# Fewer tables looked up by one-hot matmul for tiles 0 and 1, six more by gather: a recommendation tower on one core

## The chip, the core and the metric

The kernel runs on one core of a Trainium2 chip. The metric is the device time of one execution in microseconds; lower is better.

## The reference, cut to what matters

For each of 512 samples the reference takes one row of 128 floats from each of 26 tables, puts the sample's dense features ahead of them, forms all products of pairs among these 27 vectors, and sends the result through three dense layers.

```python
e = jnp.stack([tbl_0[ids[:, 0]], ..., tbl_25[ids[:, 25]]], axis=1)      # 512 x 26 x 128
combined = jnp.concatenate([dense[:, None, :], e], axis=1)              # 27 vectors a sample
interactions = jnp.einsum('bfd,bgd->bfg', combined, combined)
z = jnp.concatenate([dense, interactions[:, iu, ju]], axis=1)           # 128 + 351
h = jnp.concatenate([z, dense], axis=1)
h = jnp.maximum(h @ W_top1 + b_top1, 0.0)                               # 607 -> 512
h = jnp.maximum(h @ W_top2 + b_top2, 0.0)                               # 512 -> 256
y = h @ W_top3                                                          # 256 -> 1
```

Twelve of the tables have 1,000 rows. The others have 1,250, 12,500 or (one) 125,000 rows.

## The kernel before

The samples are four tiles of 128. The rows of the tables reach the chip in two ways.

**Gathers.** POOL issues one indirect DMA for each table and tile (L315): 128 rows of 512 bytes, one a partition. They are all issued from one loop, in order of tiles, with no wait behind the first. On PE a stage F turns up to four gathered tables (a group) from samples-by-features to features-by-samples with one transpose each (L448); ACT or DVE copies the result from the bank pA to xT (L209).

**Hot tables.** The twelve tables of 1,000 rows are "hot". They are taken two at a time (a duo, `Duo`), and each duo is done in 8 steps (a stage H). SP loads the tables in halves of four steps, 512 KB each, into a ring of five (L275), and with each duo the samples' ids, broadcast to all partitions (L267). ACT rounds a half to its high part (L332), DVE makes the low part from it (L377), and for each step DVE compares the ids with the row numbers (L386), which makes a one-hot matrix as wide as the duo has samples. PE then multiplies each of two tables' high and low parts by it (L435): four matmuls a step, summed in PSUM over the 8 steps. A duo's result is copied out by ACT (L197), or, where the two tables start at different tiles, in two copies by ACT and DVE (L201). `HOT` gives for each hot table the first tile for which it is looked up in this way; for earlier tiles it is gathered. Before, nine start at tile 0 and three at tile 2, so duos 0 to 3 are 1024 columns wide, duo 4 768 and duo 5 512; `COLD` then has 17, 17, 14 and 14 gathers for the tiles, 62 in all.

DVE and ACT run their stages in the order of the same schedule as PE. DVE's low part of half h stands in its order at step 4(h-2)+2, behind the one-hot matrix that is three steps ahead of PE: that of half 8 stands between the one-hots of steps 29 and 30 (L395 to L401). DVE thus reaches the one-hot of step 30 only when half 8 has landed and ACT has cast it.

**The rest of a tile.** G0 and G1 are the products of pairs, 64 samples each (L467: matmuls 32 rows wide and 28 columns, 64 a half); P transposes them (L479), Z turns them again (L492), and 1, 2 and 3 are the layers (L507, L518, L527). In a stage's name the number behind the colon is the tile: G1:3 is the second half of the products of tile 3, F2:3 the third group of gathered tables of tile 3. The order of all of it on PE is written out by hand: 40 steps H with the F stages that `BEHIND_STEP` puts behind some of them, then `PLAN`. The profile counts every matmul of 32-bit floats outside L435 as two, each with its own weight load.

Every engine works strictly in its order, and a wait holds back all that stands behind it. G0:0 waits for the duos that start at tile 0 (L456 to L458) and for the copies of all F stages of tile 0; each F waits for its gathers and a free bank.

Of the kernel before, what the change touches and what calls it, by code (L numbers as in the profile page):

```python
# [6 lines left out]
P = 128  # L7
# [6 lines left out]

HOT = tuple((f, 0) for f in (3, 5, 6, 10, 11, 12, 13, 16, 20)) + tuple((f, 2) for f in (21, 22, 25))
NH = len(HOT)
HROWS, HC = 1000, 8
ALWAYS = tuple(f for f in range(NS) if f not in [h for h, _ in HOT])  # L20
COLD = [ALWAYS + tuple(f for f, first in HOT[::-1] if first > t) for t in range(NT)]
PB = 4


SLOTS = (None,) + ALWAYS + tuple(f for f, _ in HOT[::-1])
COLD0 = 1
assert len(SLOTS) == NF and NH % 2 == 0 and list(HOT) == sorted(HOT, key=lambda h: h[1])


class Duo:  # L30


    def __init__(self, k):
        pair = HOT[2 * k:2 * k + 2][::-1]
        self.tables = tuple(f for f, _ in pair)
        self.first = tuple(first for _, first in pair)
        self.slot = NF - 2 - 2 * k
        self.col0 = tuple(P * first for first in self.first)
        self.width = tuple(B - c for c in self.col0)
        self.at = (0, self.width[0])  # L40
        self.cols = sum(self.width)
        self.copies = 1 if self.first[0] == self.first[1] else 2
        self.needed = min(self.first)
# [30 lines left out]

BEHIND_STEP = {9: "F0:0", 14: "F1:0", 19: "F2:0", 24: "F3:0", 26: "F4:0", 31: "F0:1", 36: "F1:1"}
PLAIN = 40
PLAN = ("H40 H41 H42 H43 F2:1 G0:0 G1:0 H44 H45 P:0 F3:1 H46 Z:0 H47 F4:1 1:0 G0:1 2:0 G1:1 3:0 "
        "F0:2 P:1 F1:2 Z:1 F2:2 1:1 F3:2 G0:2 2:1 G1:2 3:1 F0:3 P:2 F1:3 Z:2 F2:3 1:2 F3:3 "  # L80
        "G0:3 2:2 G1:3 3:2 P:3 Z:3 1:3 2:3 3:3")


def stages(words):
    for word in words.split():
        what, _, t = word.partition(":")
        yield what[0], int(t or 0), int(what[1:] or 0)


def schedule():  # L90
    for q in range(PLAIN):
        yield "H", 0, q
        yield from stages(BEHIND_STEP.get(q, ""))
    yield from stages(PLAN)


assert [n for w, _, n in schedule() if w == "H"] == list(range(STEPS))
ON_SCALAR = [(t, n) for words in BEHIND_STEP.values() for w, t, n in stages(words) if w == "F"]

# [501 lines left out]
```

## Time and profile before

| | us |
|---|---|
| median of three runs | 117.6 |
| lowest and highest | 117.05, 118.56 |
| the profiled execution | 118.04 |
| its span in the profile | 116.2 |
| PE busy (matmul) | 99.9, 86% of the span |
| PE busy (weight load) | 84.6, 73% |
| DVE busy | 59.4, 51% |
| ACT busy | 40.3, 35% |
| POOL busy | 63.4, 55% |

A row of a timeline or of the chain of waits begins with the start in us from the start of the span and a duration in us. Durations of single matmuls overlap, so the pace is read from the distance between starts, or from the chain, where each piece lasts until the next begins. Letters behind an arrow name what ended the engine's idle time; "issue" is idle time for which the profile shows nothing that the engine waited for. The granted clock of PE was 0.98 of full speed over the span; the stretches below are at full speed.

### The profile page before, as it was taken

The page shows a single profiled execution, that of the slowest core. Times are in us where ns is not written, and L with a number is a line of the kernel's source. Part 1 is how long each engine was busy: PE and PEld are TensorE (multiplying, and loading weights), DVE is VectorE, ACT ScalarE, POOL GpSimd, SP SyncE. Part 2 cuts the span into 40 slices and gives each one's busy share as a digit, 9 for nine tenths or more (in the row PEclk, how much of TensorE's full clock was granted, in tenths as well). Part 3 has the DMA queues.
Part 4 walks back from the last instruction along what each step waited for, and adds up shares of the span by engine and source line. Part 5 has one row for each costly group of instructions (what it writes and reads, how often), then busy time and mean ns, then how long its engine had stood idle before and what let it go on. Part 6 is the DMA issues. An engine that isn't in the chain of part 4 may idle for free.

```text
span 116.2 us, 3559 instructions
## 1 busy us (share of the span) xinstructions
PE 99.9 (86%) x1558; PEld 84.6 (73%) x1558; DVE 59.4 (51%) x107; ACT 40.3 (35%) x75; POOL 63.4 (55%) x69
## 2 busy tenths in 40 slices
PE   4957999999999969988898999579888898885992
PEld 4945778878888758767778889358787587863980
DVE  0019999999999499999233221223201332033020
ACT  5025357624830677820105313043211532123210
POOL 2777877777777777777777777777700000000000
PEclk9997699999999999999999999999999999999999
DMA  2999999999999952221512122112110000000000
GB/s 73 190 384 391 391 391 344 269 365 266 241 345 380 383 192 58 61 51 45 138 49 73 45 51 66 52 45 73 48 28 0 6 6 0 6 0 6 0 0 1
DMA packets 6049, 16.02 MB, mean 138 GB/s; under 512 B 1745, under 2 KB 2001, under 8 KB 5938
## 3 DMA queue, kind: packets, MB, share of 16 engines
q1 hardware_dynamic: 4050, 11.73, 31.1%
q0 software_dynamic: 1984, 4.07, 12.2%
q8 instruction: 12, 0.20, 0.7%
q14 instruction: 3, 0.02, 0.1%
HBM read 15.52 MB, written 0.00 MB: 134 GB/s over the span
## 4 chain that ended last, share of the span: by engine, by line
PE 70%; DVE 13%; issue 6%; DMA 5%; ACT 3%; SPq 1%; DVEq 0%
PE pGG L507 13%; PE pGG L435 13%; PE pGG L467 12%; PE pHH L435 8%; DVE onehot L386 8%; PE pZZ L518 7%; PE pZZ L435 6%; PE pA L448 5%; DMA tab<-in_hot_tab 5%; DVE tab_lo L377 3%; PE pA L479 2%; PE pZZ L492 2%; PE pZZ L527 2%; ACT xT L209 1%; DVE xT L201 1%
## 5 line engine op out<-in xcount | busy, mean ns | idle before, releaser
L315 POOL DMA_INDIRECT rows<-in_tbl,idx x62 | 62.6, 1009 | 20.0 <-issue 18.6
L386 DVE TENSOR_SCALAR onehot<-idb,row_of 128x1024 fp32r<-128x1024 int32 (+2 forms) x48 | 31.6, 710 | 0.0
L332 ACT CAST tab_hi<-tab 128x1024 fp32r<-128x1024 f32 (+2 forms) x14 | 13.0, 933 | 19.5 <-DMA tab<-in_hot_tab 18.3
L377 DVE TENSOR_TENSOR tab_lo<-tab,tab_hi 128x1024 fp32r<-128x1024 f32 (+2 forms) x14 | 14.9, 1066 | 9.0 <-ACT tab_hi L332 9.0
L467 PE MATMUL pGG<-xT 128*32 128x28 f32 x1024 | 13.8, 196 | 3.6 <-issue 1.3
L435 PE MATMUL pGG<-onehot,tab_hi 128*128 128x512 f32 x32 | 13.9, 435 | 3.0 <-DVE onehot L386 3.0
L467 PEld LDWEIGHTS pGG<-xT 128*32 128x32 f32 x1024 | 11.6, 109 | 6.2 <-issue 5.2
L507 PE MATMUL pGG<-zT,w 128*128 128x128 f32 x128 | 15.2, 277 | 0.9 <-ACT zT L243 0.6
L507 PEld LDWEIGHTS pGG<-zT,w 128*128 128x128 f32 x128 | 14.6, 192 | 1.8 <-ACT zT L243 1.4
L435 PE MATMUL pGG<-onehot,tab_lo 128*128 128x512 f32 x32 | 13.5, 422 | 0.0
L435 PE MATMUL pZZ<-onehot,tab_hi 128*128 128x512 f32 (+1 forms) x32 | 11.8, 380 | 0.2 <-DVE onehot L386 0.2
L448 PE MATMUL pA<-ident,rows 128*128 128x128 f32 x62 | 10.0, 277 | 1.9 <-issue 1.6
L435 PE MATMUL pZZ<-onehot,tab_lo 128*128 128x512 f32 (+1 forms) x32 | 11.5, 365 | 0.0
L435 PE MATMUL pHH<-onehot,tab_hi 128*128 128x512 f32 (+1 forms) x32 | 10.7, 349 | 0.4 <-DVE onehot L386 0.4
L209 ACT COPY xT<-pA 128x512 f32<-128x512 f32 (+1 forms) x12 | 7.8, 647 | 7.9 <-PE pA L448 7.9
L435 PEld LDWEIGHTS pGG<-onehot,tab_hi 128*128 128x128 f32 x32 | 6.5, 204 | 5.4 <-DVE tab_lo L377 3.5
L372 DVE TENSOR_SCALAR h<-pGG,sm 128x128 f32<-128x128 f32 x8 | 2.4, 347 | 15.4 <-PE pGG L507 15.4
L435 PE MATMUL pHH<-onehot,tab_lo 128*128 128x512 f32 (+1 forms) x32 | 10.3, 336 | 0.0
L448 PEld LDWEIGHTS pA<-ident,rows 128*128 128x128 f32 x62 | 7.3, 140 | 3.8 <-issue 2.1
L518 PE MATMUL pZZ<-h,w 128*128 128x128 f32 x64 | 8.2, 281 | 0.0
L219 ACT COPY gram<-pGG 128x448 f32<-128x448 f32 x4 | 2.1, 532 | 16.6 <-PE pGG L467 16.6
L518 PEld LDWEIGHTS pZZ<-h,w 128*128 128x128 f32 x64 | 7.5, 191 | 0.1
(41 smaller groups left out, 90.4 us busy)
## 6 DMA issues: line engine op xcount, KB each, us to landing
tab<-in_hot_tab SPq DMA_DIRECT2D x11, 512.0 KB, 12.5
idb<-in_hot_ids SPq DMA_DIRECT2D x4, 512.0 KB, 10.0
rows<-in_tbl,idx POOLq DMA_INDIRECT x62, 5.4
w<-in_W1p SPq DMA_DIRECT2D x1, 768.0 KB, 17.4
wd<-in_W1d SPq DMA_DIRECT2D x1, 512.0 KB, 11.8
w<-in_W2p SPq DMA_DIRECT2D x1, 512.0 KB, 18.7
idb<-in_hot_ids SPq DMA_DIRECT2D x1, 384.0 KB, 19.5
tab<-in_hot_tab SPq DMA_DIRECT2D x2, 128.0 KB, 6.0
```

Of the source, the lines that this page charges most:

```text
L209: copy(xs[:, t, :, COLD0 + i:COLD0 + i + count], pA[j][:, 0:count * P].rearrange("p (f c) -> p c f", f=count)).then_inc(a_free[j], 1)
L315: pool.indirect_dma_start(rows[:, ROW0[t] + i, :], None, tables[f], bass.IndirectOffsetOnAxis(ap=idx[:, t, f:f + 1], axis=0)).then_inc(s_r ...
L332: copy(tab_hi[:, h % PART_RING, c:e, :, :], tab[:, h % TAB_RING, c:e, :, :]).then_inc(s_hi, 1)
L372: return nc.vector.tensor_scalar(dst, src, bias, 0.0, ALU.add, ALU.max)
L377: nc.vector.tensor_tensor(tab_lo[:, h % PART_RING, c:e, :, :], tab[:, h % TAB_RING, c:e, :, :], tab_hi[:, h % PART_RING, c:e, :, :].bitcas ...
L386: nc.vector.tensor_scalar(onehot[:, q % OH_RING, 0:DUOS[k].cols], idb[:, ID0[k]:ID0[k + 1]], row_of[:, c:c + 1], None, ALU.is_equal).then_ ...
L435: last = mm(pHot[k % 3][:, i * 512 + d.col0[i]:(i + 1) * 512], buf[:, q // HALF % PART_RING, c % HALF, i, :], onehot[:, q % OH_RING, d.at[ ...
L448: last = tr(pA[j][:, f * P:(f + 1) * P], rows[:, ROW0[t] + i + f, :], ident[:, :])
L467: last = mm(pG[j][q * WIDE:(q + 1) * WIDE, i * NA:(i + 1) * NA], xT[:, t, c:c + WIDE], xT[:, t, c:c + NA], start=True, stop=True)
L479: last = tr(pA[j][:, i * P:(i + 1) * P], gram[:, n * NM:(n + 1) * NM, :].rearrange("p m g -> p (m g)"), ident[:, :])
L507: last = mm(pG[half][:, i * P:(i + 1) * P], w1[:, m, n * P:(n + 1) * P], zT[:, m, t, :], start=(m == 0), stop=(m == NM - 1))
L518: last = mm(pZ[n][:, 0:P], w2[:, k, n * P:(n + 1) * P], h1[:, k, :], start=(k == 0), stop=(k == H1 // P - 1))
```

## The change

Six tables are hot for all tiles and six for tiles 2 and 3 alone, so duos 0 to 2 are 1024 columns wide and duos 3 to 5 512, all with one copy each. Tiles 0 and 1 have 20 gathers each, in five groups of four, and the sum is 68. The F stages stand at other steps, and the end of `PLAN` has another order.

```diff
-HOT = tuple((f, 0) for f in (3, 5, 6, 10, 11, 12, 13, 16, 20)) + tuple((f, 2) for f in (21, 22, 25))
+HOT = tuple((f, 0) for f in (3, 5, 6, 10, 11, 12)) + tuple((f, 2) for f in (13, 16, 20, 21, 22, 25))
...
-BEHIND_STEP = {9: "F0:0", 14: "F1:0", 19: "F2:0", 24: "F3:0", 26: "F4:0", 31: "F0:1", 36: "F1:1"}
+BEHIND_STEP = {8: "F0:0", 13: "F1:0", 18: "F2:0", 23: "F3:0", 28: "F4:0", 33: "F0:1", 38: "F1:1"}
...
-        "F0:2 P:1 F1:2 Z:1 F2:2 1:1 F3:2 G0:2 2:1 G1:2 3:1 F0:3 P:2 F1:3 Z:2 F2:3 1:2 F3:3 "
-        "G0:3 2:2 G1:3 3:2 P:3 Z:3 1:3 2:3 3:3")
+        "F0:2 P:1 F1:2 Z:1 F2:2 1:1 F3:2 G0:2 2:1 G1:2 3:1 F0:3 P:2 F1:3 Z:2 1:2 F2:3 2:2 F3:3 "
+        "G0:3 3:2 G1:3 P:3 Z:3 1:3 2:3 3:3")
```

On DVE, at the end of the hot phase, before (the last low part, then the one-hots of the last steps, the copy of duo 4, and the copy of F2:1):

```order
L377 TENSOR_TENSOR tab_lo<-tab,tab_hi 128x1024
L386 TENSOR_SCALAR onehot<-idb,row_of 128x512 x3
L201 COPY xT<-pZZ 128x4x128
L406 TENSOR_TENSOR wd<-wd 128x512
L386 TENSOR_SCALAR onehot<-idb,row_of 128x512 x2
L209 COPY xT<-pA 128x128x4
```

The same place after the change:

```order
L386 TENSOR_SCALAR onehot<-idb,row_of 128x512 x3
L406 TENSOR_TENSOR wd<-wd 128x512
L386 TENSOR_SCALAR onehot<-idb,row_of 128x512 x2
L209 COPY xT<-pA 128x128x4
```

The copy of duo 4 has left DVE; ACT does it alone, and G0:0 no longer waits for it.

On PE, from the transposes of P:2 to the start of P:3, before (L448 x4 is F1:3, then Z:2, F2:3, 1:2, F3:3, G0:3, 2:2, G1:3, 3:2):

```order
L479 MATMUL pA<-ident,gram 128x128 x7
L448 MATMUL pA<-ident,rows 128x128 x4
L492 MATMUL pZZ<-ident,zs 96x128 x4
L448 MATMUL pA<-ident,rows 128x128 x4
L507 MATMUL pGG<-zT,w 128x128 x16
L448 MATMUL pA<-ident,rows 128x128 x2
L467 MATMUL pGG<-xT 32x28 x64
L518 MATMUL pZZ<-h,w 128x128 x8
L467 MATMUL pGG<-xT 32x28 x64
L527 MATMUL pZZ<-h,sm 1x128 x2
L479 MATMUL pA<-ident,gram 128x128 x7
```

And after the change:

```order
L479 MATMUL pA<-ident,gram 128x128 x7
L448 MATMUL pA<-ident,rows 128x128 x4
L492 MATMUL pZZ<-ident,zs 96x128 x4
L507 MATMUL pGG<-zT,w 128x128 x16
L448 MATMUL pA<-ident,rows 128x128 x4
L518 MATMUL pZZ<-h,w 128x128 x8
L448 MATMUL pA<-ident,rows 128x128 x2
L467 MATMUL pGG<-xT 32x28 x64
L527 MATMUL pZZ<-h,sm 1x128 x2
L467 MATMUL pGG<-xT 32x28 x64
L479 MATMUL pA<-ident,gram 128x128 x7
```

F2:3 has moved behind 1:2, 2:2 ahead of F3:3, and between the two halves of tile 3's products only 3:2 is left.

## Rows read from the trace of the kernel before

**Rows 1.** The page's chain that ended last, shares of the span by engine

```profile
PE 70%; DVE 13%; issue 6%; DMA 5%; ACT 3%; SPq 1%; DVEq 0%
```

**Rows 2.** Chain of waits in order of time: start us, us, what

```profile
20.66 0.44 PE pA L448 x4
...
27.12 3.65 PE pHH L435 x16
...
34.87 0.91 PE pGG L435 x4
...
62.82 0.47 PE pHH L435 x4
```

**Rows 3.** Timeline of DVE, hot phase: start us, us, engine line op, [idle before <-releaser]

```profile
39.80 1.23 DVE L377 TENSOR_TENSOR tab_lo<-tab,tab_hi 128x1024 fp32r<-128x1024 f32 x1 [1.58 <-ACT tab_hi L332]
...
51.64 1.27 DVE L386 TENSOR_SCALAR onehot<-idb,row_of 128x512 fp32r<-128x512 int32 x3
52.83 1.18 DVE L201 COPY xT<-pZZ 128x512 f32<-128x512 f32 x1
```

**Rows 4.** Timeline of ACT, cast of half 8

```profile
38.72 1.05 ACT L332 CAST tab_hi<-tab 128x1024 fp32r<-128x1024 f32 x1 [5.87 <-DMA tab<-in_hot_tab]
```

**Rows 5.** Timeline of POOL: gathers 32, 40 and 62

```profile
44.72 0.94 POOL L315 DMA_INDIRECT rows<-in_tbl,idx  x1 [0.30 <-issue]
...
55.73 0.94 POOL L315 DMA_INDIRECT rows<-in_tbl,idx  x1 [0.31 <-issue]
...
83.22 0.94 POOL L315 DMA_INDIRECT rows<-in_tbl,idx  x1 [0.30 <-issue]
```

**Rows 6.** Gathers (L315) issued at 24 to 30, 43 to 46, 80 to 85 us

```profile
DMA to landing us min/median/max: 6.7/7.7/8.5
...
DMA to landing us min/median/max: 2.5/2.5/2.6
...
DMA to landing us min/median/max: 2.5/2.7/3.5
```

**Rows 7.** The page's data moved, in 40 slices of 2.9 us

```profile
GB/s 73 190 384 391 391 391 344 269 365 266 241 345 380 383 192 58 61 51 45 138 49 73 45 51 66 52 45 73 48 28 0 6 6 0 6 0 6 0 0 1
```

**Rows 8.** Timeline of PE: products of tiles 0 and 1, F0:2, rest of G1:2

```profile
54.36 5.27 PE L467 MATMUL pGG<-xT 128*32 128x28 f32 x256 [0.48 <-DVE xT L201]
...
68.18 1.83 PE L467 MATMUL pGG<-xT 128*32 128x28 f32 x128
...
75.76 0.66 PE L448 MATMUL pA<-ident,rows 128*128 128x128 f32 x4 [1.57 <-issue]
...
89.05 0.86 PE L467 MATMUL pGG<-xT 128*32 128x28 f32 x78 [0.43 <-issue]
```

**Rows 9.** DMA by queue, stretches 73.34 to 74.32 and 86.19 to 87.61

```profile
q8 instruction: 1, 0.02, 6.1%
...
q8 instruction: 1, 0.02, 6.2%
```

**Rows 10.** Timeline of PE: F2:3, 1:2, F3:3, G0:3, 2:2, G1:3, 1:3

```profile
93.53 0.60 PE L448 MATMUL pA<-ident,rows 128*128 128x128 f32 x4
94.25 3.81 PE L507 MATMUL pGG<-zT,w 128*128 128x128 f32 x32
97.89 0.38 PE L448 MATMUL pA<-ident,rows 128*128 128x128 f32 x2
99.18 1.28 PE L467 MATMUL pGG<-xT 128*32 128x28 f32 x128 [0.90 <-issue]
100.39 2.05 PE L518 MATMUL pZZ<-h,w 128*128 128x128 f32 x16
102.37 1.51 PE L467 MATMUL pGG<-xT 128*32 128x28 f32 x125
...
107.55 3.81 PE L507 MATMUL pGG<-zT,w 128*128 128x128 f32 x32 [0.56 <-ACT zT L243]
```

## The prediction

> **What bounds the kernel now.** I read the chain of waits by engine first: PE carries 70% of it, DVE 13%, time without a cause 6%, DMA 5% [rows 1]. So PE's own work is the bound nearly everywhere, and the places where it is not are worth finding. Read in order of time, the chain and PE's timeline show three.
>
> The first is the end of the hot phase. A step of 1024 columns costs PE 3.65 / 4 = 0.91 us, one of 512 columns 0.47, a group of four transposes 0.44 [rows 2]. But from 39.80 DVE sets the pace: it stood idle 1.58 us there for ACT's cast of half 8 [rows 3], and ACT had been idle 5.87 for the load of that half [rows 4]. Behind it DVE does a low part in 1.14 (39.80 to the next start at 40.94) and one-hots, and last the copy of duo 4, 1.18 long [rows 3], before G0:0 starts at 54.36 [rows 8].
>
> The second is the gathers. POOL issues one every 1.25 us (0.94 and 0.31 of idle time between two), the 62nd and last at 83.22 [rows 5]. Landing takes 6.7 to 8.5 us beside the table loads and 2.5 to 3.5 once these are over [rows 6]; the data moved drop from 383 to 192 GB/s in the slice that ends at 43.6 us [rows 7].
>
> The third is "issue": F0:2 starts 1.57 us late at 75.76, and G1:2 stops for 0.43 until 89.05 [rows 8]. No semaphore explains these. The queue of instructions does: it moved one block of 0.02 MB from 73.34 to 74.32 and one from 86.19 to 87.61 [rows 9], and PE went on 1.45 us behind the end of each. I take it that a dense run of small matmuls can use up PE's instructions before the next block is there.
>
> **The change, part by part.**
>
> *Hot phase.* Duo 3 goes from 1024 to 512 columns: 8 x (0.91 - 0.47) = 3.5 us of PE. Duo 4 goes from 768 to 512: 8 x 0.23 = 1.9, half of the same difference a step. Six more transposes give 0.7 back. That is 4.7 us of PE work, but PE isn't what ends the phase, so I follow DVE. The ids loaded ahead of half 8 shrink by 256 KB for duo 3 and 128 KB for duo 4; at 383 to 391 GB/s [rows 7] that is 1.0 us. The low part of half 8 then starts at 38.8. From there DVE does four low parts (4 x 1.14 = 4.6) and the one-hots of steps 30 to 43, 14 of 512 columns at (52.83 - 51.64) / 3 = 0.40 each from start to start [rows 3], 5.6. That is 49.0. The last step (0.1 + 0.47) and F2:1 (0.44 + 0.1) end at 50.1; the copy of duo 4 is gone from DVE. I take G0:0 at 50.2, 4.2 us earlier. Bounds: were DVE no limit, PE would run from 34.87, with 20 steps at 0.47 and five groups at 0.44, to 46.5; with half 8 no earlier, and one-hots that don't overlap (one by itself takes 1.27 - 2 x 0.40 = 0.47), 1.0 + 1.0 later, 52.2.
>
> *Gathers in this phase.* F2:1 now needs the 32nd gather, issued at 44.72; with 2.5 it is there at 47.2, PE comes at 49.6. F4:1 needs the 40th: 55.73 + 3.5 = 59.2, and PE comes there 9.7 behind G0:0, at 59.9. Both are in time.
>
> *F4:1* turns four tables where it turned one: +0.33.
>
> *Gathers last longer.* Six more, 7.5 us of POOL, whose last is issued at 90.7 instead of 83.2 and done 0.94 later. The halves of products that run beside gathers take 1.83 (G0:1) [rows 8], the one that runs alone 1.28 (G0:3) [rows 10]. Tile 2's two halves ran behind the last gather and now run beside gathers. Nothing to 1.1 us; I take +0.7, since G1:2 stops for 0.43 anyway.
>
> *The end of the order.* F2:3 stood between Z:2 and 1:2, where 1:2 has to wait for the copy of Z:2: at tile 3, with nothing there, that gap is 0.56 [rows 10]. So it cost nothing; behind 1:2 it costs its 0.44. F3:3 to G0:3 was 0.90 [rows 10]; DVE no longer has layer 1's activation just ahead of the copy but layer 2's shorter one, -0.2. Layer 2 of tile 2 (1.98 from 100.39 to 102.37) leaves the place between G0:3 and G1:3. It is PE's work wherever it stands, so ahead of F3:3 it costs 1.98. G0:3 to the end of G1:3 took 102.37 + 1.51 - 99.18 = 4.7 with it; without it, and with 3:2 (four matmuls, 0.44), it is 1.28 + 0.44 + 1.28 = 3.0 if PE always has instructions. The pair then runs 1.5 us more closely, and G1:3 lost 0.2 already against 1.28. If the block arrives no earlier, the stall is 1.7; if it is ahead, 0. Tile 1 lost 1.57. I take 1.3, so 4.3, 0.4 less than before. The four pieces: +0.44 - 0.2 + 1.98 - 0.4 = +1.8; with no stall +0.5.
>
> The Trainium skill (Runtime: NRT & Kernel Launch, Instruction fetch mechanics) says that PE's instructions arrive in 16 KiB blocks through a queue of the sequencer's own, fetched while the present block runs, and that the crossing is "mostly hidden". By that rule the stall of 1.3 would not be there and the sum would be 1.3 lower. The rows of 73.34 and 75.76 speak for a crossing that shows.
>
> *Are the last gathers in time?* The 66th is issued at 88.2 and lands by 91.7 at the latest; F2:3 comes behind 1:2, near 95. The 68th, issued at 90.7, lands by 94.2; F3:3 comes near 97.5. Covered by 3 us; in the old order F2:3 would have come at 91, so there the cover would be gone.
>
> **Sum.** Span: 116.2 - 4.2 + 0.33 + 0.7 + 1.8 = 114.8, so -1.4. The profiled execution took 118.04, 1.84 more than its span; that stays, 116.6. It was 0.4 above the median of the runs shown, so for the median 117.6 - 1.4 = **116.2 us**.
>
> **The rivals.**
>
> *PE never runs out.* No stall in tile 3 (-1.3), and gathers don't slow tile 2's products (-0.7): 114.2. For it: G0:3 lost nothing. Against it: rows 8 and 9, and the two halves of tile 0, back to back, took 5.27 where two alone take 2.56. The skill's rule above leads here. It has 0.25, some of it with only half of the two effects, 115.0 to 115.5.
>
> *The tables arrive no earlier.* The rate dips to 241 GB/s between 26 and 32 us for reasons that the page doesn't show [rows 7]; if the load of half 8 hangs on that and not on bytes, and one-hots cost 0.47, G0:0 starts at 52.2: 118.2 at the most, 117.2 with the first alone. 0.20.
>
> *The gathers become the wait.* In PE's strict order F2:1 stands ahead of all of tile 0's products. It now needs the 32nd gather, where before the 29th did. If gathers went on landing in 8.5 us as beside the tables [rows 6], it would be there at 53.2 against 49.6, and G0:0 would start at 53.8, +3.6; F4:1 would then wait for the 40th (64.2 against 63.5), +0.7: 120.5, slower than before by 2.5%. It decides from a landing of 5 us on. Against it: of those issued from 43 to 46 us none took over 2.6. 0.06.
>
> *The change does not narrow the work.* The one-hots and ids of duos 3 to 5 are 512 wide in the new order too, so this has no chance of its own.
>
> **How the numbers follow.** The forecast has 0.49 and covers 115.4 to 117.1 by itself. The range for 8 times in 10 is 114.1 to 118.0: it takes in the first rival and most of the second. A measurement of this kernel can tell about 2% from no change, 115.25 on the fast side and 119.95 on the slow one. Faster: the first rival but its halves, and a little of the forecast's edge, 0.24. Slower: the third rival with its full price, 0.05. Within: 0.71.
>
> **What would show it.** In the profile after: the low part of half 8 at 38.8, G0:0 at 50.2 with the wait in front of it ended by F2:1 and no copy of duo 4 on DVE; one-hots of 512 columns every 0.40; F4:1 in 0.44; tile 2's halves at 1.7 or more; a stop marked "issue" inside G1:3 or just ahead of it; POOL's last gather at 90.7 with no F waiting for it. Wrong would be: a wait of F1:1, F2:1 or F4:1 without a shown cause, which is a gather; G0:0 after 51.5; G0:3 to the end of G1:3 in 3.1 us.

## The result, and the profile after

The changed kernel takes 121.3 us (median of four runs, 120.1 to 124.5) against 117.7 for the kernel before on the same chip. The ratio is 1.026, with a 95% interval from 1.017 to 1.035: slower, though the interval leaves open whether by more than 2%. The forecast was 116.2 and a measured time within 2% of no change. The execution whose trace is shown here took 124.53, some 3 us or more above the kernel's other runs (120.1 to 121.6), so not all that it shows is in the median; the granted clock of PE was 0.93 of full speed in it and 0.94 to 0.96 in the others.

The chain of waits by engine, in the page of the changed kernel:

```profile
PE 46%; POOL 30%; issue 15%; DMA 4%; ACT 2%; DVE 1%
```

DVE has left the chain, as planned, but POOL stands there with 30%, where it had nothing [rows 1]: the chain runs back through a wait for gathered rows to POOL's whole row of gathers. DVE's timeline at the end of the hot phase (start us, us, engine line op, idle before and its releaser):

```profile
38.64 1.22 DVE L377 TENSOR_TENSOR tab_lo<-tab,tab_hi 128x1024 fp32r<-128x1024 f32 x1 [2.21 <-ACT tab_hi L332]
39.78 1.67 DVE L386 TENSOR_SCALAR onehot<-idb,row_of 128x512 fp32r<-128x512 int32 x4
41.37 1.21 DVE L377 TENSOR_TENSOR tab_lo<-tab,tab_hi 128x1024 fp32r<-128x1024 f32 x1
```

The low part of half 8 came 1.16 us earlier than in [rows 3], and the one-hots take 0.40 each, (41.37 - 39.78) / 4. So far the forecast held. POOL's timeline of the same stretch and of its end:

```profile
38.33 0.94 POOL L315 DMA_INDIRECT rows<-in_tbl,idx  x1 [0.30 <-issue]
39.58 1.20 POOL L315 DMA_INDIRECT rows<-in_tbl,idx  x1 [0.30 <-issue]
41.08 2.41 POOL L315 DMA_INDIRECT rows<-in_tbl,idx  x1 [0.30 <-issue]
43.80 3.21 POOL L315 DMA_INDIRECT rows<-in_tbl,idx  x1 [0.30 <-issue]
47.31 1.62 POOL L315 DMA_INDIRECT rows<-in_tbl,idx  x1 [0.30 <-issue]
49.24 1.49 POOL L315 DMA_INDIRECT rows<-in_tbl,idx  x1 [0.30 <-issue]
51.03 0.94 POOL L315 DMA_INDIRECT rows<-in_tbl,idx  x1 [0.30 <-issue]
...
94.69 0.94 POOL L315 DMA_INDIRECT rows<-in_tbl,idx  x1 [0.30 <-issue]
```

A gather took 0.94 us in [rows 5]. Beside DVE's cycle of four narrow one-hots and a low part, two take 2.41 and 3.21. The 32nd is issued at 49.24 instead of 44.72. PE's timeline shows what that does, and what happens at the end of the order:

```profile
52.70 1.09 PE L448 MATMUL pA<-ident,rows 128*128 128x128 f32 x4 [2.95 <-DMA rows<-in_tbl,idx]
53.72 3.40 PE L467 MATMUL pGG<-xT 128*32 128x28 f32 x217
58.27 0.54 PE L467 MATMUL pGG<-xT 128*32 128x28 f32 x39 [1.16 <-issue]
...
101.40 1.28 PE L467 MATMUL pGG<-xT 128*32 128x28 f32 x128 [0.65 <-issue]
...
105.79 0.57 PE L467 MATMUL pGG<-xT 128*32 128x28 f32 x42 [1.91 <-issue]
107.14 1.73 PE L479 MATMUL pA<-ident,gram 128*128 128x128 f32 x7 [0.77 <-issue]
109.59 1.06 PE L492 MATMUL pZZ<-ident,zs 128*96 128x128 f32 x4 [0.72 <-issue]
111.20 6.66 PE L507 MATMUL pGG<-zT,w 128*128 128x128 f32 x32 [0.56 <-ACT zT L243]
```

The first row is F2:1. It waited 2.95 us for its rows, and G0:0 starts at 53.72 and not at the forecast 50.2. Inside G1:3 PE ran out of instructions for 1.91 us. Behind that Z:3 takes 1.06 us where 0.6 is usual, and layer 1 of tile 3 takes 6.66. The same 32 matmuls took 3.81 in the other tiles. The page's slices give the granted clock, in tenths; the fifth to third slices from the end are at half of full speed, 1.2 GHz instead of 2.4:

```profile
PEclk9999999999999999959999999599999999955599
```

Another slice at 5 (52.1 to 55.2 us) stands at the end of the wait of F2:1, and a third (76.7 to 79.8) behind a stop of 1.30 us in G1:1, where groups of four transposes take 1.06 us and not 0.6.

**Where the miss is, in this execution.** Its span is 122.7, the forecast span was 114.8: 7.9 too little. G0:0 came 3.5 late (53.72 against 50.2). From G0:0 to G0:3 the forecast had 44.82 + 0.33 + 0.7 + 2.22 = 48.1, and it took 101.40 - 53.72 = 47.7, 0.4 less. From G0:3 to the end the forecast had 17.0 - 0.4 = 16.6, and it took 122.7 - 101.4 = 21.3, 4.7 more. So there are two misses, one at either end. The middle came out in sum, and is taken apart further down.

### The profile page after: what moved, and what is told of

Its sections match the earlier page's. It is cut to its first block, busy times and chain, and to the rows that moved or that the text cites. A ratio compares the mean times of both kernels' runs of the same rounds, so it can differ in the third digit from the quotient of the medians.

```text
span 122.7 us, 3576 instructions
## 1 busy us (share of the span) xinstructions
PE 98.8 (80%) x1564; PEld 85.8 (70%) x1564; DVE 54.7 (45%) x106; ACT 40.3 (33%) x75; POOL 73.0 (60%) x75
## 4 chain that ended last, share of the span: by engine, by line
PE 46%; POOL 30%; issue 15%; DMA 4%; ACT 2%; DVE 1%
POOL rows L315 30%; PE pGG L507 14%; PE pGG L467 11%; PE pZZ L518 6%; PE pA L448 5%; PE pA L479 3%; DMA rows<-in_tbl,idx 3%; PE pZZ L492 2%; PE pHH L435 2%; PE pZZ L527 2%; DMA idx<-in_ids_p 2%; ACT xT L209 1%; DVE h L372 1%; DVE xT L209 0%; ACT zT L243 0%
## 5 line engine op out<-in xcount | busy, mean ns | idle before, releaser
L315 POOL DMA_INDIRECT rows<-in_tbl,idx x68 | 72.3, 1063 | 21.8 <-issue 20.4
L386 DVE TENSOR_SCALAR onehot<-idb,row_of 128x1024 fp32r<-128x1024 int32 (+1 forms) x48 | 27.6, 625 | 0.1
L377 DVE TENSOR_TENSOR tab_lo<-tab,tab_hi 128x1024 fp32r<-128x1024 f32 (+2 forms) x14 | 14.9, 1061 | 9.3 <-ACT tab_hi L332 9.3
L507 PE MATMUL pGG<-zT,w 128*128 128x128 f32 x128 | 18.0, 308 | 1.1 <-ACT zT L243 1.1
L507 PEld LDWEIGHTS pGG<-zT,w 128*128 128x128 f32 x128 | 17.5, 223 | 1.8 <-ACT zT L243 1.7
L435 PE MATMUL pGG<-onehot,tab_hi 128*128 128x512 f32 (+1 forms) x32 | 10.8, 356 | 5.9 <-DVE onehot L386 5.9
L448 PE MATMUL pA<-ident,rows 128*128 128x128 f32 x68 | 12.0, 302 | 3.3 <-DMA rows<-in_tbl,idx 3.0
L448 PEld LDWEIGHTS pA<-ident,rows 128*128 128x128 f32 x68 | 8.9, 156 | 4.9 <-issue 3.6
L209 ACT COPY xT<-pA 128x512 f32<-128x512 f32 x12 | 8.0, 668 | 9.8 <-PE pA L448 9.8
L435 PE MATMUL pHH<-onehot,tab_hi 128*128 128x512 f32 (+1 forms) x32 | 10.7, 349 | 0.2 <-DVE onehot L386 0.2
L435 PE MATMUL pGG<-onehot,tab_lo 128*128 128x512 f32 (+1 forms) x32 | 10.2, 338 | 0.0
L219 DVE COPY gram<-pGG 128x448 f32<-128x448 f32 x4 | 2.5, 625 | 14.3 <-PE pGG L467 14.3
```

The costliest lines, as they stand in the source:

```text
L209: copy(xs[:, t, :, COLD0 + i:COLD0 + i + count], pA[j][:, 0:count * P].rearrange("p (f c) -> p c f", f=count)).then_inc(a_free[j], 1)
L219: copy(gram[:, :, j * GB:(j + 1) * GB], pG[j][:, 0:GB * NA].rearrange("p (g a) -> p a g", g=GB)).then_inc(g_free[j], 1)
L315: pool.indirect_dma_start(rows[:, ROW0[t] + i, :], None, tables[f], bass.IndirectOffsetOnAxis(ap=idx[:, t, f:f + 1], axis=0)).then_inc(s_r ...
L377: nc.vector.tensor_tensor(tab_lo[:, h % PART_RING, c:e, :, :], tab[:, h % TAB_RING, c:e, :, :], tab_hi[:, h % PART_RING, c:e, :, :].bitcas ...
L386: nc.vector.tensor_scalar(onehot[:, q % OH_RING, 0:DUOS[k].cols], idb[:, ID0[k]:ID0[k + 1]], row_of[:, c:c + 1], None, ALU.is_equal).then_ ...
L435: last = mm(pHot[k % 3][:, i * 512 + d.col0[i]:(i + 1) * 512], buf[:, q // HALF % PART_RING, c % HALF, i, :], onehot[:, q % OH_RING, d.at[ ...
```

## The experiments

Two theories stood behind the first runs. **Theory A:** taking 2:2 from between G0:3 and G1:3 makes PE run out of instructions, and the clock falls behind it; this is most of the loss. **Theory B:** DVE's narrow one-hots in a row hold up POOL's gathers, and these then hold up F2:1. The rivals are named in the expectations. The median of the kernel before was 117.7, 117.5, 117.8 and 117.1 in the four groups of runs (e1 to e4; e5 to e8; e9 to e11; e12 and e13).

### e4: the new end of the order alone

```diff
 # kernel before, end of PLAN
-        "... Z:2 F2:3 1:2 F3:3 "
-        "G0:3 2:2 G1:3 3:2 P:3 Z:3 1:3 2:3 3:3"
+        "... Z:2 1:2 F2:3 2:2 F3:3 "
+        "G0:3 3:2 G1:3 P:3 Z:3 1:3 2:3 3:3"
```

> The kernel before (nine tables for all tiles, three for two) with only the new end of the order. By the theory of the instruction blocks it shows a stop in G1:3 of 1.3 to 1.9 us and is 1 to 3 us slower than the kernel before: 119 to 120.5. If the stop belongs to other things, it is within 0.6 us of 117.6.

121.4 us (119.5 to 122.7), above the expected 119 to 120.5. With nine tables for all tiles and 62 gathers, the new end alone costs 3.7 us between the medians, as much as the whole change. PE's timeline of this kernel:

```profile
99.48 1.28 PE L467 MATMUL pGG<-xT 128*32 128x28 f32 x128 [0.64 <-issue]
...
103.87 0.52 PE L467 MATMUL pGG<-xT 128*32 128x28 f32 x36 [1.86 <-issue]
105.16 0.96 PE L479 MATMUL pA<-ident,gram 128*128 128x128 f32 x7 [0.77 <-issue]
106.84 1.06 PE L492 MATMUL pZZ<-ident,zs 128*96 128x128 f32 x4 [0.72 <-ACT zs L238]
108.46 6.01 PE L507 MATMUL pGG<-zT,w 128*128 128x128 f32 x32 [0.56 <-ACT zT L243]
```

P:3 in the kernel before:

```profile
104.71 0.95 PE L479 MATMUL pA<-ident,gram 128*128 128x128 f32 x7 [0.40 <-issue]
```

G0:3 to P:3 took 5.68 us against 5.53 before (104.71 - 99.18 [rows 10]). The forecast had 0.4 less, and the stop is 0.56 longer than its 1.3: that is this difference. Two windows give the clock (the columns are busy time of PE, its weight loads, DVE, ACT, POOL, then the granted clock, DMA share, GB/s). The kernel before, then e4:

```profile
100.00:116.00 16.00, 12.07 (x265) 10.56 (x251) 2.94 (x10) 3.44 (x12) 0.00 (x0) 1.00 0.01 2
```

```profile
100.00:118.00 18.00, 13.02 (x285) 11.64 (x271) 2.59 (x9) 2.98 (x11) 0.00 (x0) 0.81 0.01 2
```

P:3 to the start of 1:3 takes 0.46 more, and 1:3 itself 6.01 - 3.81 = 2.2 more: the clock costs 2.7 us, more than the stop that it follows.

### e2: the change with the old end of the order

```diff
 # changed kernel, end of PLAN
-        "... Z:2 1:2 F2:3 2:2 F3:3 "
-        "G0:3 3:2 G1:3 P:3 Z:3 1:3 2:3 3:3"
+        "... Z:2 F2:3 1:2 F3:3 "
+        "G0:3 2:2 G1:3 3:2 P:3 Z:3 1:3 2:3 3:3"
```

> The changed kernel with the old end of the order (F2:3 ahead of 1:2, 2:2 between G0:3 and G1:3, 3:2 behind G1:3). Theory: PE runs out of instructions in G1:3 because only 3:2 stands between the two halves; the profile of the change has a stop of 1.91 us there, and a half clock behind it. With the old end this stop falls to 0.5 or less and the clock stays full through 1:3: 2 to 4 us faster than the change, 117 to 119. Rival: the stop belongs to that one execution, and the order is worth what its covers are worth, 0.5 us or less: 120 to 121. A second rival: F2:3 now waits for its gathers, so the old end is no faster.

119.3 us (118.4 to 120.3), ratio 1.013 (1.003 to 1.022), just above the expected 117 to 119. Some 2 us come back, not 3.7, because a gather takes their place. PE in this kernel:

```profile
93.16 0.92 PE L448 MATMUL pA<-ident,rows 128*128 128x128 f32 x4 [2.75 <-DMA rows<-in_tbl,idx]
93.87 5.12 PE L507 MATMUL pGG<-zT,w 128*128 128x128 f32 x32
```

F2:3 ahead of 1:2 waits 2.75 us for the last tile's gathers, and 1:2 runs behind it at a lowered clock. The end itself is sound again: the stop in G1:3 is 0.40 and 1:3 takes 3.81.

### e3: the change with F2:1 behind G1:0

```diff
 # changed kernel
-PLAN = ("H40 H41 H42 H43 F2:1 G0:0 G1:0 H44 ...
+PLAN = ("H40 H41 H42 H43 G0:0 G1:0 F2:1 H44 ...
```

> The changed kernel with F2:1 behind G1:0 instead of ahead of G0:0, so the late gathers hold back nothing. Theory one (late gathers and the clock that falls behind the wait are most of the loss): G0:0 starts at 50 instead of 53.8, no idle stretch of 3 us, 117 to 118.5. Rival (the loss sits in the end of the order): 120 to 121, since F2:1 or F3:1 only waits elsewhere.

119.6 us (117.0 to 120.8), between the two cases of its expectation. G0:0 starts at 50.19, the 50.2 of the forecast, so the 32nd gather was all that held it. The end still has its stop (1.37) and its slow 1:3 (5.81).

### e5: both

The edit of e3, and the end "Z:2 1:2 F2:3 F3:3 / G0:3 2:2 G1:3 3:2 P:3": F2:3 stays behind 1:2, 2:2 goes back between the two halves.

> The changed kernel with both cures: F2:1 behind G1:0, and 2:2 back between G0:3 and G1:3, 3:2 behind G1:3; F2:3 stays behind 1:2, where it can't hold back 1:2. Theory (the loss is one wait for late gathers, one stop for instructions in G1:3, and the half clock that each is followed by): G0:0 at 50, the block's 3.9 to 4.6 us behind the start of G0:3 hidden again under 2:2, full clock through 1:3, 115 to 117 us, faster than the kernel before by 0.5 to 2.5. Rival (moving more tables to gathers costs by itself, since six more gathers slow the products of tiles 1 and 2): 117.5 to 119.

117.6 us (12 runs, 115.2 to 120.1), ratio 0.991 (0.984 to 0.997), where 115 to 117 was expected. The four kernels nearly form a square: moving F2:1 is worth 1.7 (121.3 to 119.6), putting 2:2 back 2.0 (119.6 to 117.6), and by the other way round the old end is worth 2.0 (121.3 to 119.3) and the rest 1.7 (119.3 to 117.6). It is not quite a square, as e2 has F2:3 ahead of 1:2, where it waits 2.75 us, and e5 has it behind, so that last 1.7 is for two moves. Three of the four kernels have four runs each, which lie 1.9 to 4.4 us apart, and the prices are rough: by the ratios it is 1.6 us from the changed kernel to e2 and 2.6 from e2 to e5. Together the two edits give back all that the change had lost. They do not bring the gain: G0:0 stands at 50.16, 4.2 us ahead of [rows 8], yet the time is that of the kernel before. PE's timeline shows what eats it:

```profile
61.58 0.63 PE L448 MATMUL pA<-ident,rows 128*128 128x128 f32 x4 [1.49 <-DMA rows<-in_tbl,idx]
...
96.67 0.41 PE L448 MATMUL pA<-ident,rows 128*128 128x128 f32 x2 [0.41 <-DMA rows<-in_tbl,idx]
97.69 1.28 PE L467 MATMUL pGG<-xT 128*32 128x28 f32 x128 [0.60 <-issue]
```

F4:1 and F3:3 wait for rows. POOL's last gather is at 93.94, 10.7 later than in [rows 5], of which six gathers explain 7.5. The other 3.2 are gathers held up during the hot phase.

### e1, e8, e6: wider one-hots

```diff
 # class Duo (e8; 640 instead of 768 in e6; e1 writes all 1024)
-        self.at = (0, self.width[0])
+        self.span = max(sum(self.width), 768)
+        self.at = (self.span - sum(self.width), self.span - self.width[1])
...
-                nc.vector.tensor_scalar(onehot[:, q % OH_RING, 0:DUOS[k].cols], idb[:, ID0[k]:ID0[k + 1]],
+                nc.vector.tensor_scalar(onehot[:, q % OH_RING, 0:DUOS[k].span], idb[:, ID0[k + 1] - DUOS[k].span:ID0[k + 1]],
```

The columns ahead of the 512 are written and read by nobody. e1 and e8 start from the changed kernel, e6 from e5.

> The changed kernel, but DVE writes the one-hots of duos 3 to 5 1024 columns wide again (the left half from the ids of the duo before, unused); PE's matmuls, the loads, the gathers and the order are those of the change. Theory one: back-to-back one-hots of 512 columns keep POOL from finishing its gathers (two of them took 2.41 and 3.21 us instead of 0.94 to 1.02). Then the gathers between 40 and 50 us take 1.0 to 1.3 us again, the 32nd is issued near 45 instead of 49.2, F2:1 does not wait, and although DVE has some 3 us more to do by itself, G0:0 starts no later than 53.8 and PE's long idle stretch with the drop of its clock behind it is gone: 118 to 120 us. Theory two: the gathers are late for another reason (their DMA, or what else runs in these microseconds); then they stay at 2.4 to 3.2 us, F2:1 still waits, and the kernel is slower than the change, 122 to 124.

> The changed kernel in its own order, with the one-hots of duos 3 to 5 written 768 columns wide. It tells the width from which gathers get through. Duo 4 of the kernel before was 768 wide and its gathers took 0.94 to 0.98 us; so 0.94 to 1.1 is expected here, F2:1 without a wait of more than 0.5 us. If gathers are held up by something else in this stretch, they take over 2 us.

> The kernel of e5_both with the one-hots of duos 3 to 5 written 640 columns wide. In the first set 1024 columns let every gather finish in 1.02 us, 512 held one up for 2.4 to 3.2. If what matters is that one instruction of DVE lasts long enough for POOL to get in at its end, 640 should do much of it: gathers 1.0 to 1.3, POOL done 3 us sooner, and DVE 0.05 us longer a step, G0:0 some 0.7 later; 115 to 117.5. If what matters is how many instructions DVE puts in a row, 640 stays at 2.4 us and over.

e1: 121.4 us (119.5 to 123.0). e8: 123.5, one run. e6: 116.7 (10 runs), ratio 0.996 (0.991 to 1.001). The time of e1 is that of the changed kernel, where 118 to 120 was expected, since DVE pays for each column: F2:1 has no wait left, and G0:0 starts at 54.46 because DVE ends the phase so late. The one run of e8 has a granted clock of 0.96 and 6.12 us for 1:3, so its time says little. e6 can't be told from e5 by its ratio. But the gathers say what the runs were for. By group (line, count, busy us, mean ns of one), 36 to 54 us, the changed kernel, then e1, then e8, then e6:

```profile
L315 POOL DMA_INDIRECT rows<-in_tbl,idx x11 | 15.6, 1416 | 3.4 <-issue 3.4
```

```profile
L315 POOL DMA_INDIRECT rows<-in_tbl,idx x14 | 14.4, 1029 | 4.3 <-issue 4.3
```

```profile
L316 POOL DMA_INDIRECT rows<-in_tbl,idx x14 | 14.2, 1017 | 4.3 <-issue 4.3
```

```profile
L316 POOL DMA_INDIRECT rows<-in_tbl,idx x13 | 15.3, 1176 | 4.0 <-issue 4.0
```

With the same tables and gathers and DVE busier, a gather takes 1.03 and 1.02 us on average beside 1024 and 768 columns, 1.18 beside 640 and 1.42 beside 512. So the width of the one-hots matters, and the time that DVE is busy does not explain it.

The rows also show what theory B leaves out: the low part between the rows of one-hots, a subtraction (L377) 1.22 us long. DVE in the changed kernel, behind its rows shown above:

```profile
42.50 1.67 DVE L386 TENSOR_SCALAR onehot<-idb,row_of 128x512 fp32r<-128x512 int32 x4
44.09 1.22 DVE L377 TENSOR_TENSOR tab_lo<-tab,tab_hi 128x1024 fp32r<-128x1024 f32 x1
45.22 1.67 DVE L386 TENSOR_SCALAR onehot<-idb,row_of 128x512 fp32r<-128x512 int32 x4
```

The gather of 39.58 starts inside a low part and ends at 40.78, 0.92 behind its end. That of 41.08 starts 0.29 ahead of the next low part and ends at 43.49, 0.91 behind its end. That of 43.80 starts 0.29 ahead of the third and ends 1.70 behind it, some two one-hots later. In the fifteen profiles 62 gathers that start from 20 to 64 us take over 1.15 us, and 54 of them end 0.80 to 0.93 us behind the end of a subtraction, or of the addition of L406, that ran beside them. The first two ran their last 0.9 us, about the length of a whole gather, beside narrow one-hots. In e7 two gathers in turn start in the last narrow one-hot of a row. DVE and then POOL:

```profile
46.17 1.22 DVE L377 TENSOR_TENSOR tab_lo<-tab,tab_hi 128x1024 fp32r<-128x1024 f32 x1 [0.16 <-ACT tab_hi L332]
...
48.90 1.21 DVE L377 TENSOR_TENSOR tab_lo<-tab,tab_hi 128x1024 fp32r<-128x1024 f32 x1
```

```profile
45.64 1.18 POOL L315 DMA_INDIRECT rows<-in_tbl,idx  x1 [0.30 <-issue]
...
48.62 2.42 POOL L315 DMA_INDIRECT rows<-in_tbl,idx  x1 [0.30 <-issue]
```

Behind the first row DVE was idle for 0.16 us, and the gather took 1.18; behind the second a low part followed at once, and it took 2.42. These rows read as if a gather that starts in a narrow one-hot waits for its end, and where a low part stands right behind, for the end of that too. Most of the hold-up is then the low part's 1.2 us. The width changes where the two meet: in e8 a gather and a low part start together at 42.80, in e1 a gather starts at 42.64, 0.13 ahead of the low part, and neither is held up. Why these get through, no run here shows.

### e7, e10, e11, e9: fewer tables moved

```diff
 # kernel before (e7)
-HOT = tuple((f, 0) for f in (3, 5, 6, 10, 11, 12, 13, 16, 20)) + tuple((f, 2) for f in (21, 22, 25))
+HOT = tuple((f, 0) for f in (3, 5, 6, 10, 11, 12, 13, 16)) + tuple((f, 2) for f in (20, 21, 22, 25))
```

e10 is e7 with F2:1 behind G1:0. e11 has seven tables for all tiles and five for tiles 2 and 3. e9 is e7 with 640-column one-hots in the last two duos. The order is the old one in the other three, and behind F2:1 in e10 too.

> The kernel before with eight tables for all tiles and four for tiles 2 and 3 (64 gathers), its old order: the part of the change that makes duo 4 512 wide and takes its copy off DVE. DVE does 16 steps of 512 columns instead of 8. Theory: 8 x 0.25 + 1.2 us less on DVE ahead of G0:0, one or two gathers held up in the two low parts more, no wait that matters: G0:0 1.5 to 3 us earlier, 115.5 to 117. Rival: a gather held up to 2.4 us makes F2:1 wait: 118 to 119.5.

> The same kernel of eight tables with F2:1 moved behind G1:0. My theory: F2:1 had no wait there (32nd gather in time), so moving it changes nothing in sum: G0:0 about 0.4 us earlier and the rest as it was, 115.3 to 116.3. If the strict place of F2:1 did cost (a hidden wait of its bank or of the copy on DVE ahead of G0:0), it gains 1 us or more: under 115.

> Seven tables for all tiles and five for tiles 2 and 3, 66 gathers, everything else as before. Between the eight (115.8) and the six with the old end (119.3). My theory: PE and DVE get 0.9 us shorter up to G0:0 than with eight, but there are more 512-column one-hots beside more gathers: a gather of over 2 us appears two or three times and the last gather comes at 90 to 91.5 us, F2:3 or F3:3 waits up to 1 us for its rows. G0:0 at 51.3, time 116 to 117.5. If the gain of eight goes on with each table taken away (no threshold), 115.0 or less.

> Eight tables for all tiles and four for tiles 2 and 3 (the kernel that took 115.8 us), in which the one-hots of the two 512-column duos are written 640 columns wide (the first 128 are not read). My theory: the rest of the hold-up of POOL by these one-hots (gathers of 2.42 and 1.62 at 43 to 51 us there) falls to 1.5 or less and the last gather comes about 2 us earlier; DVE gets longer by 16 x 0.08 = 1.3 us but ends the phase, so G0:0 comes 0.5 to 1 us later than 52.22. No F waited there, so the time is 115.5 to 117. If the gathers' lateness cost something that the waits don't show, it is under 115.2.

e7: 115.8 us (10 runs), ratio 0.983 (0.977 to 0.989). e10: 115.7, 0.984 (0.972 to 0.995). e11: 116.9, 0.994 (0.988 to 1.000). e9: 117.8, 0.998 (0.991 to 1.005). One table moved from all tiles to tiles 2 and 3 is a gain: G0:0 at 52.22 and no F that waits. The second is none: in e11 G0:0 comes at 52.53, later than in e7 and than the 51.3 expected, and PE stops there for 1.50 us until 72.97. Moving F2:1 where it has no wait changes nothing (e10). e9 missed its 115.5 to 117, and says that wider one-hots cost more than they bring once no F waits: G0:0 slips by 1.1, to 53.30. The medians are 2.0 apart, and the other 0.9 is not explained.

### e12, e13: something else between the narrow one-hots

Open was whether a row of four one-hots holds up POOL or the share of time that DVE spends on them. e12 keeps their number and width, and puts half a low part behind every two, where e5 has a whole one behind every four. It thus changes three things at once: the length of a row, the length of a low part (0.69 instead of 1.22 us), and the size of a load.

```diff
 # e5 (e12), e7 (e13)
-SPLITS = [(0, 0, 1), (0, 1, 2), (0, 2, 4)] + [(h, 0, HALF) for h in range(1, NHALF)]
+SPLITS = [(0, 0, 1), (0, 1, 2), (0, 2, 4)] + [(h, 0, HALF) for h in range(1, 6)] + [
+    (h, c, c + 2) for h in range(6, NHALF) for c in (0, 2)]
...
                     if n % HALF == 2 and n // HALF + 2 < NHALF:
                         low_part(splits_of(n // HALF + 2)[0])
+                    if n % HALF == 0 and 6 <= n // HALF + 1 < NHALF:
+                        low_part(splits_of(n // HALF + 1)[1])
```

> The kernel of e5 (six and six tables, F2:1 behind G1:0, 2:2 between G0:3 and G1:3) in which each half of duos 3 to 5 is loaded, cast and given its low part in two pieces of two steps, so that on DVE one low part stands behind every two 512-column one-hots and not behind every four; the one-hots are as narrow as before. My theory (a row of narrow one-hots on DVE holds up a gather on POOL until another kind of instruction comes): no gather from 38 to 52 us takes over 1.8 us where e5 had 2.42, 1.59 and 2.41, the last is issued by 92 instead of 93.94, and F4:1's wait of 1.49 goes. DVE pays 6 more instructions of some 0.1: 116.0 to 117.0 against e5's 117.6. Rival (it is the share of time in which DVE runs narrow one-hots, whatever stands between them): the gathers lose the same 3 us in all, in smaller pieces, the last at 93.5 or later, 117.5 to 118.5.

> The kernel of eight tables (115.8) with the same split of the low parts in halves 6 to 11. My theory: the gathers of 1.62 and 2.42 us become 1.5 or less, but no F waited for its rows there, so only DVE's extra instructions count: G0:0 at 52.2 to 52.8, 115.6 to 116.6. If smaller loads also start DVE earlier (its wait for ACT's cast of half 8 is a wait for the first two steps only), G0:0 comes up to 0.5 earlier: 115.2 or less.

e12: **114.25 us** (113.6 to 115.6), ratio 0.975 (0.971 to 0.979), faster than the kernel before and than the changed one, and better than its expectation. Against e5 it is 1.6% by the two ratios, 1.8 us. e13: 115.25, 0.988 (0.982 to 0.994), no gain on e7 (0.983), although G0:0 comes at 50.59, 1.6 us ahead of e7's and of what was expected. DVE and POOL in e12:

```profile
42.12 0.69 DVE L378 TENSOR_TENSOR tab_lo<-tab,tab_hi 128x512 fp32r<-128x512 f32 x1
42.72 0.88 DVE L387 TENSOR_SCALAR onehot<-idb,row_of 128x512 fp32r<-128x512 int32 x2
43.51 0.69 DVE L378 TENSOR_TENSOR tab_lo<-tab,tab_hi 128x512 fp32r<-128x512 f32 x1
```

```profile
41.23 1.09 POOL L316 DMA_INDIRECT rows<-in_tbl,idx  x1 [0.30 <-issue]
42.63 1.09 POOL L316 DMA_INDIRECT rows<-in_tbl,idx  x1 [0.30 <-issue]
44.02 1.09 POOL L316 DMA_INDIRECT rows<-in_tbl,idx  x1 [0.30 <-issue]
...
90.84 0.95 POOL L316 DMA_INDIRECT rows<-in_tbl,idx  x1 [0.30 <-issue]
```

DVE's cycle is 1.40 us, POOL's too: 42.63 - 41.23. A gather slips through in each cycle and takes 1.09: that of 42.63 starts 0.18 ahead of the end of a low part and ends 0.91 behind it. The share of DVE's time in narrow one-hots is the same as in the changed kernel (0.79 of 1.39 against 1.59 of 2.72), so the rival, the share, falls. In e13 six gathers start 0.25 to 0.35 ahead of such a shorter low part and take only 1.15 to 1.18. Whether the shorter rows or the shorter low parts let the gathers through is not separated. The last gather is issued at 90.84; the forecast had 90.7.

The order of PE and the tables are e5's, and up to G0:3 it gains 3.3 us on e5 in the profile. G0:0 starts at 48.65 instead of 50.16. Of that 1.5, 0.8 is the first low part of half 8, which waits for two steps of tables and not four (37.93 against 38.70); the rest lies in DVE's row behind it and is not taken apart. F4:1 waits 0.36 instead of 1.49, and G0:3 starts at 94.38 instead of 97.69. Smaller loads and gathers on time came in one edit, so their shares are known only by these rows. e13 speaks for the gathers: with the same edit, and no F that had waited, an earlier G0:0 brought no gain.

## Why the prediction was wrong, step by step

- **Hot phase on DVE: right.** Low part of half 8 forecast at 38.8, measured 38.64; one-hots at 0.40; the last matmul of H43 starts on PE at 49.48, and H43 was forecast to end at 49.6.
- **"F2:1 now needs the 32nd gather, issued at 44.72": this step failed.** It took POOL's pace of before for granted. The gather was issued at 49.24 and its rows came 3.3 us later, at 52.57, and of the 4.2 us at G0:0 0.6 were left. The change shortened DVE's cycle of four one-hots and a low part from 3.7 us (39.80 to 43.47) to 2.7 (41.37 to 44.09), and more gathers had a low part at their start or right behind it. The trace of before had a row on this which the prediction did not read, from a low part that starts at 50.50, ahead of the three narrow one-hots of [rows 3]; POOL, kernel before:

```profile
51.00 1.62 POOL L315 DMA_INDIRECT rows<-in_tbl,idx  x1 [0.30 <-issue]
```

- **The third rival** (the gathers become the wait) named the place, F2:1, and the other side of the result. Its mechanism was another: it decides by a landing of over 5 us, and landing took 3.3. The late issue was in no case.
- **The middle: right in its sum, partly by luck.** F4:1 came without a wait, and tile 2's halves took 1.81 and 1.82 as forecast. The interval G0:0 to G0:3 was 0.4 below the forecast, but of pieces that miss both ways. G0:0 to F0:2 took 20.97 us against 21.40 before, where 0.33 more was forecast. F0:2 to Z:2 took 18.64 against 17.31, 1.3 more and not 0.7, of which 0.9 is the half clock at 76.7 to 79.8. Z:2 to G0:3 took 8.07 against 6.11, 2.0 more and not 2.2.
- **"In the old order the cover would be gone": right in e2,** where F2:3 waited 2.75. In the new order F3:3 came late enough, at 100.37, because G0:0 was late too; with G0:0 on time in e5, it waited 0.41 for its rows. The forecast cover of 3 us rested on POOL's old pace.
- **"The interval G0:3 to G1:3 shrinks by 0.4 with a stall of 1.3": this step failed by size.** The stops were 1.91 in the changed kernel and 1.86 in e4. The runs show why no gain could be there: from the start of G0:3 to PE's going on inside G1:3 it is 3.86 to 4.55 in the five kernels with the new end (4.39 in the changed one and in e4), and 4.55 in e5, 4.56 in e12 and 4.61 in e7 with 2:2 in between. In e4 a block of instructions (0.02 MB) is moved from 101.1 us on, 1.6 behind the start of G0:3, and in e5 from 100.0 on, 2.3 behind it; PE goes on at 103.87 and 102.24. So the instructions come at nearly the same time behind G0:3 whatever PE does meanwhile, and 2:2's 1.98 us lay under that wait for nothing. Moved ahead of F3:3 it cost its length, the 2.0 above. The Trainium skill's rule that the prediction weighed (Runtime: NRT & Kernel Launch, Instruction fetch mechanics: the crossing is "mostly hidden") is not borne out here: with little work around it the crossing shows with 1.4 to 2.0 us in all five kernels that have the new end.
- **The clock was in no step: the largest miss.** The prediction took every duration at full clock. In the profiles with the new end, 1:3 took 5.8 to 6.7 us in four of five (e1 had 3.81, with a stop of 1.64). In the ten profiles with 2:2 between the halves it took 3.81 in eight and 5.44 in two (e10, e12), whose stop was under 0.4. So in these profiles a lowered clock is more frequent behind the long stop, which is not its only cause; what decides in a single execution stays open. The granted clock of the five executions of the changed kernel on record is 0.93 to 0.96, and that of the kernel before beside e1 to e4 0.97 to 1.00. In the changed kernel's profile the lowered clock cost 4.1 of the 4.7 us that the end missed by: P:3 to 1:3 took 4.06 against 2.84, 1:3 to 3:3 took 9.06 against 6.21. The Trainium skill (TensorE: Matmul & The Clock Gate, What's actually happening) says that the throttled state is the default and that activity releases it; the rows agree, as the slow stretches shown here stand behind idle time of PE.

In the medians, 5.1 us lie between the forecast and the measured time. Undoing both steps brings back 3.7 (e5), and e12's edit, after which POOL's last gather is issued at the forecast time, brings 3.4 more. That is past the forecast: both kernels also have 2:2 in its free place, and e12 has an earlier G0:0.

## What to carry to other kernels

Before more work is given to one engine, look in the trace for what its neighbours do to it: a gather that takes longer than the others is a price, and the instruction on the neighbour at whose end it goes on names the cause. One row of before (1.62 instead of 0.94) gave both. Work that stands in a gap which something else ends is free, and moved away it costs its full length; mark such gaps by a time from an earlier start that does not change when the work does. Where an engine gets a new idle stretch, allow for a lowered clock behind it as a case of its own.

## What the runs showed of the hardware

- A gather's instruction on POOL takes 0.94 us. In the changed kernel, one that starts inside a subtraction on DVE (128x1024, 1.22 us) ends 0.9 us behind the end of that and takes 1.2 to 1.6. One that starts 0.29 ahead of it, in a row of four 512-column one-hots of 0.40 us each, ends 0.9 or 1.7 behind the subtraction and takes 2.4 or 3.2. With two one-hots in a row and subtractions half as long: 1.09. Of 768 columns or more, four in a row: 1.02 on average, with one of 1.96 that started inside a subtraction. The Trainium skill (SBUF — State Buffer, Who interferes with whom) says that instructions such as these one-hots (`tensor_scalar`) can enter a mode of two ports, in which DVE holds the port pair that it shares with GpSimd for the whole instruction, and that GpSimd is blocked for so long. The trace agrees that POOL is held up, but one one-hot of 0.48 us can't account for 2.3; by the ends of the gathers it is mostly the subtraction that they wait for. Why 768 columns let the gathers through, no run here shows.
- A stop of PE for instructions inside G1:3 ends 3.9 to 4.7 us behind the start of G0:3, with 2:2 in between or not, in the twelve profiles that have it.
- Layer 1's 32 matmuls take 3.81 us at full clock and up to 6.66 behind idle stretches that are 0.3 to 2 us long each.
